# A Perceiver layer on one core: the context arrives features first, TensorE doesn't transpose it, and GpSimd makes the rests of its chunks

**Profiler page.** The page is one execution under the profiler, slowest core; times in us unless marked ns, Lnnn a source line. Parts: engine busy times, 40 slices in busy tenths (PEclk is TensorE's granted clock), DMA queues, the critical chain, the costliest instruction groups (busy, mean ns, idle before and its releaser), DMA issues.

```text
span 348.0 us, 8374 instructions
## 1 busy us (share of the span) xinstructions
PE 332.6 (96%) x2930; PEld 240.3 (69%) x2930; DVE 223.0 (64%) x392; ACT 192.1 (55%) x369; POOL 112.3 (32%) x202
## 2 busy tenths in 40 slices
PE   7999785999999999999999999999899999999996
PEld 3764553777777777777777777777656866876664
DVE  1877673767667667586676766765766349876552
ACT  3553232676676666775766677765965612434220
POOL 1340831341331322413313123133551144663320
PEclk9999998999999999999999999999999999999999
DMA  7990298865777649869697599795940000000002
GB/s 268 406 126 0 63 208 191 173 116 153 108 186 153 121 154 125 176 155 113 172 179 99 156 112 215 156 182 160 130 55 2 2 6 6 6 9 6 2 32 90
DMA packets 40796, 41.52 MB, mean 119 GB/s; under 512 B 20112, under 2 KB 35472, under 8 KB 38672
## 3 DMA queue, kind: packets, MB, share of 16 engines
q1 hardware_dynamic: 40336, 41.00, 56.4%
q10 hardware_dynamic: 432, 0.13, 0.2%
HBM read 24.07 MB, written 1.05 MB: 72 GB/s over the span
## 4 chain that ended last, share of the span: by engine, by line
PE 85%; DVE 5%; DMA 2%; SPq 2%; ACT 2%; issue 1%; POOL 1%; ACTq 0%; DVEq 0%; POOLq 0%
PE b_d L1032 8%; PE b_c L1091 8%; PE b_s L1053 8%; PE b_v L1007 4%; PE b_c L1227 4%; PE b_k L1009 4%; PE b_k L1007 4%; PE b_k L1008 4%; PE b_v L1009 4%; PE b_v L1008 4%; PE b_x L979 4%; PE b_t L979 3%; DMA kstack<-kparts 2%; PE b_c L1212 2%; PE b_v L1058 2%; PE b_v L1117 1%
## 5 line engine op out<-in xcount | busy, mean ns | idle before, releaser
L789 DVE TENSOR_REDUCE negmax<-b_s 128x1 f32<-128x512 f32 x128 | 88.0, 688 | 70.6 <-PE b_s L1053 63.1
L594 ACT ACTIVATE region<-b_c 128x512 f32<-128x512 f32 x128 | 74.6, 597 | 53.6 <-PE b_c L1091 32.3
L1053 PE MATMUL b_s<-kstack,qstack 96*128 96x512 bf16 x128 | 49.5, 387 | 7.9 <-DMA kstack<-kparts 3.6
L1091 PEld LDWEIGHTS b_c<-qstack,kstack 108*128 108x128 bf16 x512 | 32.7, 98 | 26.6 <-issue 21.7
L1091 PE MATMUL b_c<-qstack,kstack 108*128 108x128 bf16 x512 | 50.5, 222 | 0.0
L476 POOL TENSOR_TENSOR mwide<-negmax,zeros 128x4 bf16<-128x4 f32 x32 | 6.4, 199 | 108.7 <-DVE negmax L789 108.7
L467 POOL TENSOR_TENSOR kparts<-kres,zeros 128x512 bf16<-128x512 f32 x16 | 18.9, 1180 | 40.3 <-DVE kres L774 40.3
L1007 PE MATMUL b_v<-cT_h,wkv_h 128*128 128x512 f32 x64 | 31.3, 489 | 0.0
L1032 PE MATMUL b_d<-region,vaug 128*17 128x128 f32 x1024 | 31.1, 273 | 0.0
L1007 PE MATMUL b_k<-cT_h,wkv_h 128*128 128x512 f32 x64 | 30.8, 481 | 0.0
L1032 PEld LDWEIGHTS b_d<-region,vaug 128*17 128x17 f32 x1024 | 26.6, 97 | 1.8 <-issue 0.2
(11 more groups left out here) (380 smaller groups left out, 663.8 us busy)
## 6 DMA issues: line engine op xcount, KB each, us to landing
cx<-in_ctx_dram SPq DMA_DIRECT2D x16, 1024.0 KB, 4.9
kstack<-kparts SPq DMA_DIRECT2D x96, 128.0 KB, 4.5
qstack<-region SPq DMA_DIRECT2D x76, 32.0 KB, 3.0
xs<-in_x_dram SPq DMA_DIRECT2D x1, 1024.0 KB, 8.1
region<-in_L_xattn_Wq_dram SPq DMA_DIRECT2D x1, 1024.0 KB, 10.2
cx<-in_L_xattn_Wo_dram SPq DMA_DIRECT2D x8, 128.0 KB, 4.3
cx<-in_L_attn_Wq_dram SPq DMA_DIRECT2D x1, 1024.0 KB, 5.4
region<-in_L_attn_Wo_dram SPq DMA_DIRECT2D x8, 128.0 KB, 7.4
```

What stands on the lines that cost most here:

```text
L594: nc.scalar.activation(pT[:, g], b_c[g % 2][:].rearrange("p (a n) -> p a n", a=KT), ACT.Exp, scale=SCALE).then_inc(exp_ready, 1)
L789: nc.vector.tensor_reduce(negmax[:, n % 2, g:g + 1], b_s[:], AX, ALU.max, negate=True).then_inc(max_ready, 1)
L1053: nc.tensor.matmul(b_s[:], qstack[0:STACK, g, n % 4], kstack[0:STACK, n % 4, g], start=True, stop=True).then_inc(s_ready, 1)
L1091: last = nc.tensor.matmul(b_c[g % 2][:, P * a:P * a + P], kstack[0:ROWS, m % 4, g, P * a:P * a + P], qstack[0:ROWS, g, m % 4], start=True, ...
```

**Timings so far.**

- runs: 349.44, 349.91, 350.54 us (median 349.91)
- profiled execution, first to last instruction: 348.0 us
- TensorE busy: 332.6 us, 96%
- VectorE, ScalarE, GpSimd busy: 223.0, 192.1, 112.3 us
- slots 2 to 13: 14.1 us each

**Computes.**

```python
x = x + xattn(layernorm(x), ctx)        # x (16, 32, 512), ctx (16, 512, 512); 32 query heads, 8 key heads, head size 16
x = x + attn(layernorm(x))              # causal, rotary, the same heads
x = x + ffn(layernorm(x))               # one 512x512 matmul, weights unpacked from 3 bits, and a bias

def xattn(q, ctx):                      # Wq, Wo 512x512; Wk, Wv 512x128
    q = (q @ Wq) by heads; k = (ctx @ Wk) by 8 heads; v = (ctx @ Wv) by 8 heads   # each k, v head serves 4 query heads
    return softmax(q k^T / 4) v @ Wo
```

**Patch.**

- Before the launch the context is laid out as features x keys, Wq and Wk with the heads' order that the kernel used to make, both Wo as the kernel keeps them. DMAs then load plain runs.
- TensorE doesn't transpose the context. ScalarE makes the high part from the loaded chunk in SBUF, and for batches 2 to 15 GpSimd (`low_context`), not VectorE, the rest. Feature p * 4 + c is row p of chunk c, in the context and in Wk and Wv alike.
- A load of the context waits for the rests (ctx_low) of the batch that it overwrites, not for its transposes; batch 3 is loaded in the opening.
- Bank b_x, now free, is the second bank of the scores in odd steps up to slot 13 (`score_bank`), and a score waits for the maximum before the last one.
- In the opening batch 0 comes in four DMAs, the copies of Wq in heads' order go, and 9 of 14 warming matmuls stay (4 further ones go).

```diff
@@ -155,7 +155,7 @@
         pT = region[:, 0:G * KT * P].rearrange("p (g a n) -> p g a n", g=G, a=KT)
-        xwq = xwq.rearrange("p (c n) -> p c n", c=C)
+        xwq = xwq.rearrange("p (c r n) -> p c r n", c=C, r=R)
...
@@ -247,6 +244,7 @@
         ctx_loaded = [sem(f"ctx_loaded{i}") for i in range(2)]
+        first_ctx = [sem(f"first_ctx{c}") for c in range(C - 1)]
@@ -310,6 +308,10 @@
+        def score_bank(n, g, trip):
+
+            return b_x if g % 2 and (looped(trip) or n < B - 2) else b_s
+
@@ -344,7 +346,7 @@
             def load_ctx(m, trip):
-                sp.dma_start(cx[:, m % 2], ctx_d[4 * trip + m].rearrange("(p a) d -> p a d", a=KT)).then_inc(ctx_loaded[m % 2], 16)
+                sp.dma_start(cx[:, m % 2], ctx_d[4 * trip + m].rearrange("(p c) k -> p c k", c=C)).then_inc(ctx_loaded[m % 2], 16)
@@ -359,13 +361,15 @@
             def opening():
-                sp.dma_start(wkv_raw[:, 0], xwk_d.rearrange("(c p) m -> p c m", p=P)).then_inc(wk_loaded, 16)
-                load_ctx(0, 0)
-                sp.dma_start(wkv_raw[:, 1], xwv_d.rearrange("(c p) m -> p c m", p=P)).then_inc(wv_loaded, 16)
+                sp.dma_start(wkv_raw[:, 0], xwk_d.rearrange("(p c) m -> p c m", c=C)).then_inc(wk_loaded, 16)
+                first = ctx_d[0].rearrange("(p c) k -> p c k", c=C)
+                for c in range(C):
+                    sp.dma_start(cx[:, 0, c], first[:, c]).then_inc((*first_ctx, ctx_loaded[0])[c], 16)
+                sp.dma_start(wkv_raw[:, 1], xwv_d.rearrange("(p c) m -> p c m", c=C)).then_inc(wv_loaded, 16)
                 sp.dma_start(xs[:], xf).then_inc(x_loaded, 16)
-                sp.dma_start(xwq, xwq_d.rearrange("(c p) n -> p c n", p=P)).then_inc(xwq_loaded, 16)
+                sp.dma_start(xwq, xwq_d.rearrange("(c p) r n -> p c r n", p=P)).then_inc(xwq_loaded, 16)
                 load_ctx(1, 0)
-                sp.wait_ge(ctx_transposed, C)
+                sp.wait_ge(ctx_low, C)
@@ -376,6 +380,8 @@
+                sp.wait_ge(ctx_low, 2 * C)
+                load_ctx(3, 0)
@@ -390,13 +396,13 @@
-                    passed, transposed, split = (
+                    passed, halved, split = (
...
                 else:
-                    passed, transposed, split = G * (n - 1), C * m + C, m + 1
-                if live(n + 3, trip):
-                    sp.wait_ge(ctx_transposed, transposed)
+                    passed, halved, split = G * (n - 1), C * m + C, m + 1
+                if live(n + 3, trip) and (looped(trip) or n > 0):
+                    sp.wait_ge(ctx_low, halved)
@@ -419,19 +425,14 @@
-                    sp.wait_ge(ctx_transposed, C * (B - 1))
-                    for g in range(G):
-                        sp.dma_start(wo[HD * g:HD * g + HD],
-                                     xwo_d[R * HD * g:R * HD * (g + 1)].rearrange("(r d) n -> d r n", r=R)).then_inc(weights_loaded, 16)
+                    sp.wait_ge(ctx_low, C * (B - 1))
+                    sp.dma_start(wo, xwo_d).then_inc(weights_loaded, 16)
                 if n == B - 2:
-                    sp.wait_ge(ctx_transposed, C * B)
+                    sp.wait_ge(ctx_low, C * B)
...
                     sp.wait_ge(qstack_loaded[(B - 1) % 4], 16 * SLOTS * (B // 4 - 1))
-
-                    for g in range(G):
-                        sp.dma_start(swo[HD * g:HD * g + HD],
-                                     swo_d[R * HD * g:R * HD * (g + 1)].rearrange("(r d) n -> d r n", r=R)).then_inc(tail_weights_loaded, 16)
+                    sp.dma_start(swo, swo_d).then_inc(tail_weights_loaded, 16)
@@ -493,15 +494,25 @@
+            def low_context(m, c, trip):
+
+                if live(m, trip):
+                    wait(pool, ctx_high, C, m, c + 1, trip)
+                    nc.gpsimd.tensor_tensor(cT_l[:, c], cx[:, m % 2, c], cT_h[:, c].bitcast(F32), ALU.subtract).then_inc(ctx_low, 1)
+
...
                     max_parts(n - 1, 1, trip)
+                low_context(n + 2, 0, trip)
...
                     low_keys_values()
+                low_context(n + 2, 1, trip)
...
                     max_parts(n, 0, trip)
+                low_context(n + 2, 2, trip)
+                low_context(n + 2, 3, trip)
@@ -544,10 +555,6 @@
                 nc.gpsimd.tensor_tensor(wkv_l[:, 1], wkv_raw[:, 1], wkv_h[:, 1].bitcast(F32), ALU.subtract).then_inc(wv_split, 1)
-                pool.wait_ge(xwq_loaded, 16)
-                for c in (2, 3):
-                    nc.gpsimd.tensor_copy(wq_dg[:, c].rearrange("p r (d g) -> p r d g", g=G),
-                                          xwq[:, c].rearrange("p (g r d) -> p r d g", g=G, r=R)).then_inc(wq_ordered, 1)
@@ -608,9 +615,10 @@
                         m, c = n + 2, g // 2
-                        wait(act, ctx_transposed, C, m, c + 1, trip)
+                        if c == 0:
+                            wait_ring(act, ctx_loaded, m, trip)
                         wait(act, v_chunk, C, m - 1, c + 1, trip)
-                        nc.scalar.activation(cT_h[:, c], b_tx[c % 2][:], ACT.Copy).then_inc(ctx_high, 1)
+                        nc.scalar.activation(cT_h[:, c], cx[:, m % 2, c], ACT.Copy).then_inc(ctx_high, 1)
@@ -693,9 +701,9 @@
-                act.wait_ge(ctx_transposed, C * m + c + 1)
+                act.wait_ge(ctx_loaded[1] if m else (*first_ctx, ctx_loaded[0])[c], 16)
                 count(act, v_chunk, C * (m - 1) + c + 1)
-                nc.scalar.activation(cT_h[:, c], (b_first[c] if m == 0 else b_tx[c % 2])[:], ACT.Copy).then_inc(ctx_high, 1)
+                nc.scalar.activation(cT_h[:, c], cx[:, m, c], ACT.Copy).then_inc(ctx_high, 1)
@@ -707,8 +715,7 @@
                 act.wait_ge(wk_loaded, 16)
-                nc.scalar.activation(wkv_h[:, 0].rearrange("p c (d g) -> p c d g", g=G),
-                                     wkv_raw[:, 0].rearrange("p c (g d) -> p c d g", g=G), ACT.Copy).then_inc(wk_high, 1)
+                nc.scalar.activation(wkv_h[:, 0], wkv_raw[:, 0], ACT.Copy).then_inc(wk_high, 1)
@@ -723,9 +730,6 @@
                 nc.scalar.activation(rstd[:], rstd[:], ACT.Exp, scale=-0.5).then_inc(ln1_rstd, 1)
-                act.wait_ge(xwq_loaded, 16)
-                nc.scalar.activation(wq_dg[:, 0].rearrange("p r (d g) -> p r d g", g=G),
-                                     xwq[:, 0].rearrange("p (g r d) -> p r d g", g=G, r=R), ACT.Copy).then_inc(wq_ordered, 1)
@@ -786,7 +790,7 @@
                             wait(dve, mpart_res, 2, n - 2, g // HALF + 1, trip)
-                        nc.vector.tensor_reduce(negmax[:, n % 2, g:g + 1], b_s[:], AX, ALU.max, negate=True).then_inc(max_ready, 1)
+                        nc.vector.tensor_reduce(negmax[:, n % 2, g:g + 1], score_bank(n, g, trip)[:], AX, ALU.max, negate=True).then_inc(max_ready, 1)
@@ -794,11 +798,6 @@
                         copy_values(n + 1, trip)
-                    if g % 2 == 0 and live(n + 2, trip):
-
-                        m, c = n + 2, g // 2
-                        wait(dve, ctx_high, C, m, c + 1, trip)
-                        nc.vector.tensor_tensor(cT_l[:, c], b_tx[c % 2][:], cT_h[:, c].bitcast(F32), ALU.subtract).then_inc(ctx_low, 1)
@@ -830,8 +829,7 @@
                 dve.wait_ge(ctx_high, C * m + c + 1)
-                nc.vector.tensor_tensor(cT_l[:, c], (b_first[c] if m == 0 else b_tx[c % 2])[:], cT_h[:, c].bitcast(F32),
-                                        ALU.subtract).then_inc(ctx_low, 1)
+                nc.vector.tensor_tensor(cT_l[:, c], cx[:, m, c], cT_h[:, c].bitcast(F32), ALU.subtract).then_inc(ctx_low, 1)
@@ -846,9 +844,7 @@
                 dve.wait_ge(wk_high, 1)
-                nc.vector.tensor_tensor(wkv_l[:, 0].rearrange("p c (d g) -> p c d g", g=G),
-                                        wkv_raw[:, 0].rearrange("p c (g d) -> p c d g", g=G),
-                                        wkv_h[:, 0].rearrange("p c (d g) -> p c d g", g=G).bitcast(F32), ALU.subtract).then_inc(wk_split, 1)
+                nc.vector.tensor_tensor(wkv_l[:, 0], wkv_raw[:, 0], wkv_h[:, 0].bitcast(F32), ALU.subtract).then_inc(wk_split, 1)
@@ -862,9 +858,6 @@
                 key_residue(0, 0)
-                dve.wait_ge(xwq_loaded, 16)
-                nc.vector.tensor_copy(wq_dg[:, 1].rearrange("p r (d g) -> p r d g", g=G),
-                                      xwq[:, 1].rearrange("p (g r d) -> p r d g", g=G, r=R)).then_inc(wq_ordered, 1)
@@ -968,34 +961,15 @@
         def _(pe):
-            def ctx_part(m, c, a, trip):
-
-                if a == 0:
-                    if c == 0:
-                        wait_ring(pe, ctx_loaded, m, trip)
-                    wait(pe, ctx_low, C, m, c - 1, trip)
-                    if not looped(trip) and (m, c) == (1, 1):
-                        pe.wait_ge(xhT_ready, 1)
-                piece = nc.tensor.transpose(b_tx[c % 2][:, P * a:P * a + P], cx[:, m % 2, a, P * c:P * c + P], ident[:])
-                if a == KT - 1:
-                    piece.then_inc(ctx_transposed, 1)
-
...
                     pe.wait_ge(w_ready, 1)
```

(64 more changed lines are left out.)

10 lines of the change are left out of this document (4 added, 6 removed).

**Outcome.** New time over old: 0.9643, so faster.

The changed kernel takes 337.01 us (median of 4 runs, 336.10 to 337.64) against 349.68 (348.64 to 350.54): ratio 0.9643 [0.9615, 0.9670], faster. The forecast was 331.0 with 321 to 341. That is inside the range of 321 to 341, but outside the forecast's own 327 to 335, and at the lower end of what rival 3 gave (337 to 342). The profiled execution spans 334.3 us, 13.7 less than before; the forecast was 18.9. Every execution has both a time and a span: this one took 336.10, 1.8 more than its span, so the median stands 2.7 above the span because the profiled execution is the fastest of the four.

The account below looks back on a forecast made before the run. TensorE, busy 96% of 348.0 us, was taken as the bound. 348.0 - 13.1 (slots 2 to 13) - 6.3 (opening, slots 0 and 1) + 0.5 (slot 14, tail) = 329.1 span; median 1.9 above: 331.0, range 321 to 341.

Parts of the forecast that it names:

- rival 3: GpSimd rests at 1.5 us, or stacked keys landing after 6 or more: slots 13.5 to 14.0, 337 to 342; chance 25%.
- (a): In each slot, the turned values' transposes (vT) wait for ScalarE's copy: +0.22 us.
- (b): In each slot, step 5's V matmul waits for VectorE's copy to vaug: +0.35, plus 0.08 after the wait.
- (c): In each slot, the K matmul after score 0 waits for GpSimd's rest of chunk 3: +0.30 us (0.17 to 0.36).
- The opening and slots 0 and 1: Up to slot 2's start: near 62.9 against 69.32, so 6.3 us less, bounds 3.5 and 8.5.
- fourth rival: Granted clock falls after TensorE waits: far slower in the slots (chance 2%), 1 to 3 us in the opening.
- Batch 1's keys: Before slot 1: stacked keys land near 49.4 with the median of 4.5 us, 53 with 8.2; slot 1 starts at 51.1.
- The tail: Slot 14 and after: K of batch 15 waits 0.3, the later swq load costs 0.2; together +0.5 us.
- Waits hidden: In the slots, the waits for vT, b_v and chunk 3 cost nothing: slot 12.1 to 12.3, time 321; chance 16%.
- Later rests or keys: The same as rival 3: slots of 13.5 to 14.0 us, 337 to 342; chance 25%.
- VectorE and GpSimd excluding each other: In the slots, their work adds to 15.7 us each: 363 us, slower; chance 4% with lesser forms.
- The port rule: In the slots, VectorE and GpSimd lock only for two SBUF inputs or two-port mode on VectorE; nothing counted.

Follow-up runs that it names:

- a2: Changed kernel with two unread identity transposes a step put back on TensorE for batches 2 to 15: 350.64 us, ratio 1.0041.
- a4: Changed kernel with ScalarE making the high part of chunk 3 a step earlier, in step 5: 334.56 us, ratio 0.9553.
- c1: Changed kernel with a4's edit, batch 0's context in one 1 MB load, and VectorE's values copied ahead of the normalisation: 327.43 us, ratio 0.9348.
- a1: The changed kernel run again with no edit: 337.85 us, ratio 0.9663.
- b1: Changed kernel with GpSimd's subtraction for w_ready moved behind slot 0's rests: 337.72 us, ratio 0.9625.
- a3: Changed kernel with VectorE instead of GpSimd making the rests of batches 2 to 15: median 337.64 us, ratio 0.9573.

**Why the prediction was right, and where it was off.**

**The slots: right.** 12.07 of TensorE work plus (a), (b), (c) was to give 13.0; it is 13.12 on average. In the slot above (a) is 0.19 (forecast 0.22), (b) 0.39 (0.43), (c) 0.28 (0.30); the other 0.2 are gaps of 0.11 at the score of step 0 and between steps 6 and 7, which I had not counted. a2 shows that the transposes were the gain, a4 and c1 that (c) and (b) are where they were said to be: removed one behind the other they gave back 0.28 and 0.38. (a) was not tested by itself. -11.7 came instead of -13.1: 12 x 0.1, and 0.25 for keys at slot 14. VectorE's work in the slot is 7.13, not 6.7, off the path; and the lower bound of (c) adds up to 0.15, not 0.17.

**The opening and slots 0 and 1: mis-sized.** -2.35 in place of -6.3, below the bound of -3.5. It has three parts, and the clock is in two of them.
- First score: 0.3 earlier, forecast 2.3. The sentence that ScalarE can start when a quarter of the 1 MB is there was true (the first K matmul started at 6.2 to 7.2, with one load at 7.9 to 8.2, before at 10.21), but I priced the split at nothing: three more issues of 0.43 us, and 65 GB/s less from DMA engines that were full (0.98). So x landed at 12.46, not at 10.3 as before, and the last V product of batch 0 came at 16.44, 0.8 us later than before (15.66); from there to the first score the change gained 1.1 (24.9 for 26.0). With one load the first score stands at 39.9 on average, near my 39.3. The second thing I left out is the clock in the opening: in a1 it made 2.7 us, in the first profile nothing behind 12.45, so its 41.32 was luck against the 43.0 of its group. The Trainium skill (Perfetto Trace Analysis, DMA Optimizations) says that splitting a DMA may let the work finish sooner if the DMA engines are generally idle, and that batching transfers of 2 KB into 4 or 8 KB can raise the throughput. The trace of before showed the engines busy (0.98), so the first rule gave the split no support; on the second the trace agrees in that the one load was faster (393 GB/s for 217), but 2 KB pieces also moved at 401.
- Slot 0: 13.1 long, forecast 11.8 (39.3 to 51.1). GpSimd's subtraction held it, as forecast, but the granted clock of 0.50 from 45 to 51 us was in my fourth rival and not in the sum. By an estimate it cost 2.1 us: from 47.02 to 51.48 some 10.5 products of 0.43 us in place of 0.23.
- Batch 1's keys: forecast to land near 49.4. They landed at 53.55, 0.85 before slot 1 began: the last copy was issued at 46.81, 1.0 earlier than before and not 2.9, and took 6.7 us, not the median of 4.5. In b1 they landed at 55.93, 12.3 behind the first score. The six key copies stand behind the queries' on SyncE. So even without GpSimd's hold slot 1 could not have begun at 51.1 after a first score at 39.3 (39.3 + 12.3 = 51.6). In slot 1 and at slot 2 it is keys again (1.19).

**The tail: right,** +0.35 for +0.5, with another wait in it: 0.67 us for vT in slot 14. The 0.35 and the 0.5 are both small against the spread, so this agreement tells little.

**The rivals.** Waits hidden: no, each was there. Later rests or keys: the measured 337.0 is at the lower end of this rival's 337 to 342, but not by its mechanism, which wanted slots of 13.5 and more (13.12) and rests of 1.5 us (1.28); the time is there because of the opening. The keys' landing rose from a median of 4.5 to 5.7 us, but TensorE waited for it at slots 2 and 14 only (1.19 and 0.25); with shorter slots it waits 1.83 at slot 14 (a4) or 1.87 at slot 13 (c1). VectorE and GpSimd excluding each other: not in the slots, where the maximum stays at 0.69. The port rule that I cited (the Trainium skill, SBUF — State Buffer, Who interferes with whom) met its other half in a3: with two inputs in SBUF VectorE took 3.97 us beside GpSimd's 3.64. So the change kept clear of it for as long as VectorE does not make the rests. The clock: 1.00 in slots 2 to 13, with waits of 0.2 to 0.4 us, as forecast; 0.50 in slot 0, and in the opening too.

**Open.** What of the split slows its DMAs; and what the granted clock of the first 18 us does with the warming matmuls back or with the loads earlier. Openings of one kernel differ by it, and no run holds it fixed.

**What to carry to other kernels.**

When work leaves the engine that is the bound, walk its program with the new distances and ask of every place what comes last there: three waits of 0.2 to 0.4 us took 0.9 us of a possible 2 in each slot, and two of them went by moving one instruction on an engine that was 54% (VectorE) or 72% (ScalarE) busy there. Before splitting a load so that its first part comes sooner, look whether the DMA engines are idle at that time; if they are full, count the extra issues and the lower throughput against everything that is queued behind. When TensorE stands longer than before, look at the granted clock where it starts again: the wait and the slow stretch behind it are two costs. An idle stretch that is taken away gives only what lies between it and the next late thing (b1), so look up both.

**What the runs showed of the hardware.**

- Four loads of 256 KB, each of 2 KB pieces out of every 8 KB, in place of one with 8 KB pieces: 290 to 316 GB/s instead of 350 to 364 from 2 to 10 us, at DMA shares of 0.89 to 1.00 and 0.95 to 0.98. Pieces of 2 KB one behind the other moved at 401 GB/s.
- VectorE's 128x512 subtraction with both inputs in SBUF: 0.68 us alone, 3.97 us beside GpSimd's 3.64 us one. A maximum read from PSUM keeps its 0.69 beside GpSimd's 1.28.
- After TensorE had waited 4.15 us (after), 3.92 (b1) and 3.11 (a3), the granted clock was 0.50 for 4 us or more with TensorE at work, and matmuls started 0.43 us apart in place of 0.23. At waits of 0.2 to 0.4 us in every slot it stayed at 1.00.
